# A conditional group of 128 rows ahead of an unconditional fourth group in a mixture-of-experts stage

**Profiler page.** How to read it: one execution, slowest core, us unless ns; L and a number is a source line. 1 busy time by engine, 2 the same in 40 slices (tenths; PEclk the granted TensorE clock), 3 DMA queues, 4 the chain that set the end, 5 groups by cost and what they waited for, 6 DMA issues and landing times. The chain is left out here.

```text
span 2208.6 us, 67119 instructions
## 1 busy us (share of the span) xinstructions
PE 2029.0 (92%) x22711; PEld 1503.7 (68%) x22712; DVE 1663.8 (75%) x3294; ACT 1152.4 (52%) x2826; POOL 1608.2 (73%) x1776
## 2 busy tenths in 40 slices
PE   1899999999999999999419999999999999999997
PEld 1567677767766777766316777777777777777775
DVE  6688999999989999997416676776666677666774
ACT  3355655656556556565214554555555455555553
POOL 7336787778777877777667777777777777777775
PEclk9999999999999999999659999999999999999999
DMA  3101101111011101111017888778887878887875
GB/s 105 38 28 41 39 29 33 34 38 34 29 33 38 34 29 33 38 34 37 25 51 164 167 185 182 159 180 186 180 170 167 184 176 172 183 185 162 176 160 94
DMA packets 141452, 222.72 MB, mean 101 GB/s; under 512 B 32944, under 2 KB 65840, under 8 KB 141360
## 3 DMA queue, kind: packets, MB, share of 16 engines
q0 software_dynamic: 74752, 144.02, 32.9%
q1 hardware_dynamic: 62000, 69.24, 10.2%
q10 hardware_dynamic: 4608, 8.39, 1.0%
HBM read 136.34 MB, written 96.73 MB: 106 GB/s over the span
## 5 line engine op out<-in xcount | busy, mean ns | idle before, releaser
L2132 POOL DMA_INDIRECT out_dram<-y,m_add x300 | 500.3, 1668 | 172.1 <-POOLq L2140 115.4
L2258 PE MATMUL ps<-xh,wh 128*128 128x256 f16 x1752 | 399.1, 273 | 6.4 <-PEq L2270 6.4
L2259 PE MATMUL ps<-xh,wl 128*128 128x256 f16 x1752 | 399.0, 273 | 0.0
L2124 POOL DMA_INDIRECT xg<-z_scratch,slot_t x292 | 294.4, 1008 | 96.5 <-issue 86.8
L627 POOL DMA_INDIRECT slot_scratch<-pair,slots x256 | 286.2, 1118 | 72.4 <-issue 46.6
L2335 ACT ACTIVATE y<-ps,wts_now 128x512 f32<-128x512 f32 x294 | 185.2, 681 | 143.3 <-ACTq L2334 143.2
L2263 PE MATMUL ps<-xl,wh 128*128 128x256 f16 x1752 | 239.0, 273 | 0.0
L2409 DVE SCALAR_TENSOR_TENSOR hx<-ps,s 64x256 f16<-64x256 f32 x146 | 62.2, 426 | 219.4 <-DVEq L2432 218.5
L2258 PEld LDWEIGHTS ps<-xh,wh 128*128 128x128 f16 x1752 | 171.6, 98 | 48.3 <-issue 15.2
L2351 ACT ACTIVATE xh<-ps 128x512 f16<-128x512 f32 x146 | 87.2, 597 | 224.6 <-ACTq L2350 224.6
L2259 PEld LDWEIGHTS ps<-xh,wl 128*128 128x128 f16 x1752 | 171.6, 98 | 33.5 <-issue 0.3
(11 more groups left out here) (341 smaller groups left out, 5237.6 us busy)
## 6 DMA issues: line engine op xcount, KB each, us to landing
wst<-in_L_ffn_w_gate_dram SPq DMA_DIRECT2D x32, 384.0 KB
wst<-in_L_ffn_w_up_dram SPq DMA_DIRECT2D x32, 384.0 KB
xt<-in_x_dram SPq DMA_DIRECT2D x32, 256.0 KB, 2.5
ct<-in_ctx_dram SPq DMA_DIRECT2D x32, 256.0 KB, 2.6
out_dram<-x SPq DMA_DIRECT2D x32, 256.0 KB, 2.1
z_scratch<-zn ACTq DMA_DIRECT2D x32, 256.0 KB
wdst<-in_L_ffn_w_down_dram SPq DMA_DIRECT2D x32, 256.0 KB
out_dram<-y,m_add POOLq DMA_INDIRECT x300, 5.2
```

The source lines that it names most:

```text
L2124: pool.indirect_dma_start(out=xg[b][:, h, :], out_offset=None, in_=z_d[:, :], in_offset=bass.IndirectOffsetOnAxis(ap=rows(h), axis=0)).the ...
L2132: pool.indirect_dma_start(out=acc_d[:, :], out_offset=bass.IndirectOffsetOnAxis(ap=m_add[:, k, h:h + 1], axis=0), in_=y[:, k, h, :], in_of ...
L2258: pe.matmul(ps[:, dst, 0:GROUP], wh[:, j, k, c0:c0 + P], xh[:, k, :], start=(k == 0), stop=False)
L2259: pe.matmul(ps[:, dst, 0:GROUP], wl[:, j, k, c0:c0 + P], xh[:, k, :], start=False, stop=False)
```

**Old kernel.**

| | before |
|---|---|
| time, median of 3 runs | 2210.95 us (2208.6 to 2214.37) |
| time of the profiled execution | 2210.35 us |
| its span | 2208.6 us |
| PE busy (TensorE matmul) | 2029.0 us, 92% |
| DVE busy (VectorE) | 1663.8 us, 75% |
| POOL busy (GpSimd) | 1608.2 us, 73% |
| ACT busy (ScalarE) | 1152.4 us, 52% |
| expert groups: first and last start of their first ScalarE copy | 1150.3 and 2187.9 us |

**Computes.**

```python
x = x.reshape(-1, H)                                  # 4096 x 512
probs = softmax(x @ gate_w); w, sel = top_k(probs, 8); w = w / w.sum(-1)
C = 2 * (4096 * 8 // 32)                              # room for 2048 rows per expert
# pairs (token, expert) sorted by expert; empty slots point at a row of zeros
xg  = x_pad[t_slot].reshape(32, C, 512)
g   = einsum('ech,ehi->eci', xg, w_gate)              # 512 -> 192
u   = einsum('ech,ehi->eci', xg, w_up)
y   = einsum('eci,eih->ech', silu(g) * u, w_down)     # 192 -> 512
out = zeros(4097, 512).at[t_slot].add(w_slot * y)[:4096]
```

**Modification.**

- GpSimd, TensorE, ScalarE and VectorE now run the third and the fourth group (2 and 3) of every expert without a branch.
- An expert with more than 1024 pairs runs a group of 128 rows (its rows 1024 to 1151) between the third and the fourth. It gathers once and has its transposes, splits, gate and up products over 128 rows, but its down products, its scaling and its two scatters are those of a whole group; the second half of the scatter has indices past the last token.
- An expert with more than 1152 pairs then runs a group of 256 rows from row 1152 on; the groups past 1280 follow under branches as before, where there are such.
- The buffers `y` are given out in another order, and the gathers and scatters of GpSimd stand in another order.

```diff
+        spare_rows = sbw("spare_rows", [P, 1], U32)
...
+            HALF_FROM = 4 * GROUP
+            HALF_TO = HALF_FROM + P
...
                 def expert(e):                                  # GpSimd
                     n = pool.value_load(counts[0:1, e:e + 1], min_val=1, max_val=CAP)
-                    with pool.If(n > 2 * GROUP):
-                        gather_group(e, 2, 2)
-                    add_rows(y_buffer(0))
-                    with pool.If(n > 3 * GROUP):
+                    more = e + 1 < ne
+                    gather_group(e, 2, 2)
+                    add_rows(2)
+                    with pool.If(n > HALF_FROM):
+                        gather_half(e)
+                    with pool.If(n <= HALF_FROM):
                         gather_group(e, 3, 3)
                     earlier_experts_added()
-                    add_rows(y_buffer(1))
...
+                    with pool.If(n > HALF_FROM):
+                        gather_group(e, 3, 3)
+                    add_rows(0)
+                    with pool.If(n <= HALF_FROM):
                         if more:
                             gather_group(e + 1, 1, 1)
+                        add_rows(1)
+                    with pool.If(n > HALF_FROM):
+                        if more:
+                            gather_group(e + 1, 0, 0)
+                        add_rows(2)
+                        if more:
+                            gather_group(e + 1, 1, 1)
+                        add_rows(1)
+                        with pool.If(n > HALF_TO):
+                            gather_rest(e)
+                            add_rows(0)
...
-                def gate_up(j):                                 # TensorE
+                def gate_up(j, parts=2):
+                    t = slice(0, parts * P)
...
-                            pe.matmul(ps[:, dst, 0:GROUP], wh[:, j, k, c0:c0 + P], xh[:, k, :], start=(k == 0), stop=False)
+                            pe.matmul(ps[:, dst, t], wh[:, j, k, c0:c0 + P], xh[:, k, t], start=(k == 0), stop=False)
...
-                    def group(g, b):
-                        turn(b)
+                    def group(b, parts=2):
+                        turn(b, parts)
                         down(j, b)
-                        gate_up(j)
-                    group(1, 1)
+                        gate_up(j, parts)
+                    group(1)
                     n = count_of(pe, e)
-                    written_out_groups(pe, n, group)
+                    group(2)
+                    with pe.If(n > HALF_FROM):
+                        group(4, 1)
+                    group(3)
+                    with pe.If(n > HALF_TO):
+                        group(4)
...
-                    with act.Fori(1, NGRP // 2) as two:         # ScalarE
-                        for g in range(2):
-                            with act.If(n > two * (2 * GROUP) + g * GROUP):
-                                group(c0 + two * 4 + 2 * g, y_buffer(2 + g))
+                    group(c0 + 4, 0)
+                    with act.If(n > HALF_FROM):
+                        group(c0 + 8, 2, parts=1, note=note_first)
+                    group(c0 + 6, 1)
+                    with act.If(n > HALF_TO):
+                        group(c0 + 9, 0, note=note_first)
```

More of the change, by code:

```diff
@@ L693, in experts_constants @@
                     pool.memset(wts_now[:, :], 0.0)
+                    pool.iota(spare_rows[:, :].bitcast(mybir.dt.int32), pattern=[[P, 1]], base=TOK, channel_multiplier=1).then_inc(pool_step, 1)
+                    pool.wait_ge(pool_step, 1)
+                    pool.sem_inc(pool_step, -1)
                     for n, t_ in enumerate((rows_now[:, :], m_add[:, 0, :], m_add[:, 1, :], m_add[:, 2, :])):
@@ L2117, in _, with gather @@
             def _(pool):
-                def gather(b, rows):
+                def gather(b, rows, parts=2):
                     pool.wait_ge(rows_free[b], 1)
                     pool.sem_inc(rows_free[b], -1)
-                    for h in range(2):
+                    for h in range(parts):
                         pool.indirect_dma_start(out=xg[b][:, h, :], out_offset=None, in_=z_d[:, :],
@@ L2157, in gather_group, with gather_half, gather_rest @@
                     gather(b, lambda h: slot_t[:, col + h, 0:1])
+                def gather_half(e):
+                    gather(4, lambda h: slot_t[:, e * (CAP // P) + HALF_FROM // P, 0:1], 1)
+                def gather_rest(e):
+                    gather(4, lambda h: slot_t[:, e * (CAP // P) + HALF_TO // P + h, 0:1])
                 def expert(e):
                     n = pool.value_load(counts[0:1, e:e + 1], min_val=1, max_val=CAP)
-                    with pool.If(n > 2 * GROUP):
-                        gather_group(e, 2, 2)
@@ L2163, in expert @@
-                    add_rows(y_buffer(0))
-                    with pool.If(n > 3 * GROUP):
+                    more = e + 1 < ne
[4 more added lines that the diff above has]
+                    with pool.If(n <= HALF_FROM):
                         gather_group(e, 3, 3)
                     earlier_experts_added()
-                    add_rows(y_buffer(1))
-                    more = e + 1 < ne
+                    add_rows(1)
@@ L2169, in expert @@
                     if more:
-                        with pool.If(n <= 4 * GROUP):
+                        with pool.If(n <= HALF_FROM):
                             gather_group(e + 1, 0, 0)
[L2172 to L2185, removed]
+                    with pool.If(n > HALF_FROM):
+                        gather_group(e, 3, 3)
+                    add_rows(0)
+                    with pool.If(n <= HALF_FROM):
                         if more:
                             gather_group(e + 1, 1, 1)
-                        add_rows(y_buffer(4))
@@ L2189, in expert @@
[L2189 to L2194, removed]
+                        add_rows(1)
[5 more added lines that the diff above has]
+                            gather_group(e + 1, 1, 1)
+                        add_rows(1)
+                        with pool.If(n > HALF_TO):
+                            gather_rest(e)
+                            add_rows(0)
+                            with pool.If(n > USUAL * GROUP):
+                                gather_group(e, USUAL, 2)
+                                add_rows(1)
+                            for g in range(USUAL + 1, NGRP):
+                                with pool.If(n > g * GROUP):
+                                    gather_group(e, g, 3)
+                                    add_rows(0)
@@ L2207, in _ @@
                 pool.sem_inc(pool_step, -1)
-                first_scatter(y_buffer(0))
+                first_scatter(2)
                 first_scatter(1)
@@ L2219, in _, with turn @@
                     pe.reg_mov(n_landed[b], 0)
-                def turn(b):
-                    pe.reg_add(n_landed[b], n_landed[b], 32)
+                def turn(b, parts=2):
+                    pe.reg_add(n_landed[b], n_landed[b], 16 * parts)
                     pe.wait_ge(landed[b], pe.snap(n_landed[b], min_val=32, max_val=32 * E * NGRP))
@@ L2252, in down @@
                         pe.matmul(o, hl1[:, t], dh[:, j, 0, :], start=False, stop=True).then_inc(y_ps, 1)
-                def gate_up(j):
+                def gate_up(j, parts=2):
+                    t = slice(0, parts * P)
                     def with_xh(c0, dst):
                         for k in range(KC):
-                            pe.matmul(ps[:, dst, 0:GROUP], wh[:, j, k, c0:c0 + P], xh[:, k, :], start=(k == 0), stop=False)
-                            pe.matmul(ps[:, dst, 0:GROUP], wl[:, j, k, c0:c0 + P], xh[:, k, :], start=False, stop=False)
+                            pe.matmul(ps[:, dst, t], wh[:, j, k, c0:c0 + P], xh[:, k, t], start=(k == 0), stop=False)
+                            pe.matmul(ps[:, dst, t], wl[:, j, k, c0:c0 + P], xh[:, k, t], start=False, stop=False)
                     def with_xl(c0, dst, signal):
                         for k in range(KC):
-                            m = pe.matmul(ps[:, dst, 0:GROUP], wh[:, j, k, c0:c0 + P], xl[:, k, :], start=False,
+                            m = pe.matmul(ps[:, dst, t], wh[:, j, k, c0:c0 + P], xl[:, k, t], start=False,
                                           stop=(k == KC - 1))
@@ L2285, in expert @@
                     gate_up(j)
-                    def group(g, b):
-                        turn(b)
+                    def group(b, parts=2):
+                        turn(b, parts)
                         down(j, b)
-                        gate_up(j)
-                    group(1, 1)
+                        gate_up(j, parts)
+                    group(1)
                     n = count_of(pe, e)
-                    written_out_groups(pe, n, group)
+                    group(2)
[4 more added lines that the diff above has]
+                        group(4)
+                        with pe.If(n > USUAL * GROUP):
+                            group(2)
```

(64 more changed lines are left out.)

**Outcome.** Run time went up by 4.6%.

The changed kernel took 2313.61 us (median of 8 runs, 2309.33 to 2320.74) against 2211.95 us in 8 runs of the kernel before: a ratio of 1.0462, with a 95% interval of 1.0448 to 1.0477. It is slower by 102 us; 2190 us had been forecast.

The account below looks back on a forecast made before the run. TensorE was taken to bound the expert stage, with hardly any idle time. Half groups saving 33 us, less 13 us for experts above 1152 pairs, minus some stalls, plus 3 us for branches, gave 2190 us, between 2170 and 2209.

Parts of the forecast that it names:

- all that removed branches could touch: Expert stage: 15.2 us of issue and 6.4 us of waits for gathers, of which 3 us was counted as gain.
- The count of experts above 1152 pairs: Expert stage: two or three of 18 experts above 1152, from a chance spread of about 28, allowed two to three times.
- break-even: Expert stage: five experts above 1152 pairs, where half groups saved and half groups added were said to cancel.
- The reading of the group count: Expert stage: 146 = 128 + 18 groups, taken as 18 experts with 1025 to 1280 pairs, five groups each.
- the sum: Expert stage: 33 us saved less 13 us paid, minus some stalls, plus 3 us for branches: about 21 us gained.
- The saving of a half group: Experts up to 1152 pairs: gate and up fall 1.6 us, transposes 0.5 us, down products stay: 2.1 us each.
- some stalls: Half groups: an unsized deduction from the gain; whole scaling of 1.26 us was to delay silu by some tenths.
- the bound used: TensorE's gate and up products: a 128-column float16 product in a dense stream costs at most 0.066 us.
- The forecast way to the other side: Expert stage: eight experts exceed 1152, 21 us saved against 41 us paid, 2230 us; slower overall was given 0.12.

**Why the prediction was wrong.**

The forecast was a gain of 21 us, 2190 us; the changed kernel took 2313.61 us, 102 us more than before.

**The main cause: gathers that go out too late.** The change put GpSimd's instructions in a new order. For an expert above 1152 pairs it gathers the rows of the group that TensorE needs next only behind the gathers for the next expert's first two groups and the four scatters that stand among them; for one above 1280 pairs the gathers of the group after it stand behind two more scatters, which wait for a result themselves. TensorE waited for gathered rows eight times, 61.1 us in all (6.4 us before), and after each wait it ran at the lower clock: behind all eight, the eight transposes of a group took 1.97 us in place of 1.04, and the granted clock read 0.50 (1.2 GHz) for the 3.2 us behind one of them. With these gathers issued earlier and nothing else changed, the kernel took 2235.96 us, 77.7 us less, which is over three quarters of the 102 us; with only the gathers behind the five waits of the first kind moved, it took 2269.92 us. The section "The HAM clock gate" of the Trainium skill's page "TensorE: Matmul & The Clock Gate" says that "the default state is throttled, and activity releases the throttle"; the trace agrees, with 1.00 before the wait, 0.50 after it, and 0.86 in the 5 us that followed.

**The step that failed: the wait for gathered rows, put at nothing new.** The prediction took TensorE as the only limit of the stage, read two figures of idle time, 15.2 us of issue and 6.4 us for gathers, as "all that removed branches could touch", and never asked what the new order on GpSimd does to the moment when rows land. A bound engine with hardly any idle time stays bound only while its input comes in time. The order could have been costed from the diff and the trace before. There a scatter takes 1.67 us and a gather 1.01 us, each with about 0.3 us of issue, and a gather lands 4.4 us after its issue (median; the line of that trace's DMA view stands below). In one timeline of that trace ScalarE has a group's result ready at 1502.3 us, and TensorE starts on the next rows at 1504.9 us, 2.6 us later. Two scatters, one gather and the landing of a second come to 3.9 + 1.3 + 4.4 = 9.6 us, an estimate from these figures: some 7 us of waiting each time. The waits measured 6.6 to 9.0 us.

```profile
xg<-z_scratch,slot_t POOLq DMA_INDIRECT x292, 4.4
```

GpSimd's 73% of busy time says nothing on that: it shows the mean and not which instruction stands behind which. The Trainium skill's page "TensorE: Matmul & The Clock Gate" ("Architectural detail: the array is 16× 32×32, not 1× 128×128") says that "GPSIMD is per-Q7 strict FIFO", first in, first out; the trace agrees, as the late gather starts at 1366.84 us, 0.3 us behind the scatter at 1364.76 us (1.77 us long), and not ahead of it.

**The count of experts above 1152 pairs** was guessed at two or three. The trace after shows five, which by the prediction's own arithmetic was break-even. By the distance from group to group each costs 5.51 us of work (5.1 forecast): 27.6 us in place of 13.

**The reading of the group count.** 146 groups were taken as 128 + 18, with no expert below 769 pairs. They are 128 + 17 + 3 - 2: two experts had three groups and now run four. With groups 2 and 3 unconditional and nothing else changed the kernel took 2226.5 us, 13.5 us more than before, a term that the sum did not have. 10.9 us of its trace are the two added groups. The forecast gave 3 us to the removed branches: in that trace twelve of the thirteen experts that had four groups before take 2.1 us less together, which is of the forecast size, but the two added groups outweigh it.

**The saving of a half group** was put at 2.1 us, less "some stalls"; it measured 1.45 us. The products were even cheaper than the bound used (0.056 us, not 0.066), and from the transposes of a half group to those of the next group TensorE took 4.70 us in place of 6.96, 2.26 us less. But ScalarE's scaling and notes stay whole: in one timeline they end at 1355.55 us, ScalarE starts the half group's silu at 1355.74 us, VectorE has the low part at 1357.08 us, and TensorE waits 0.64 us ahead of the next down products. The group behind a half group so takes TensorE 7.76 us, 0.8 us more than others. That ScalarE delays VectorE is read from this timeline; no run changed it. For 12 experts 1.45 us would make 17 us; measured expert by expert, eleven of them gave 13.1 us, and the twelfth lost 6.1 us.

**The sum with the measured terms:** 13.5 us (fourth group always) + 5 x 5.51 us - 12 x 1.45 us = 23.7 us, against 23.0 us measured with the gathers early (2235.96 less 2213.01 for the kernel before in the same session); and 77.7 us of late gathers on top. That 23.7 and 23.0 us agree so closely is partly luck: the 12 experts gave less than the sum says, and those with four groups took 6.6 us less than before, of which the kernel with only the branches removed shows no more than 2.1 us. The forecast way to the other side, 2230 us through more experts above 1152 pairs, named a real mechanism, but even its time is 84 us short, as it too left out the gathers.

**What held:** TensorE bounds the stage where rows are there (6.96 us from group to group in every kernel), a 128-column product costs half of a 256-column one (0.056 against 0.110 us), and the down products stay whole.

**What to carry to other kernels.**

When a change reorders an in-order queue that feeds the limiting engine, write down for every item when its consumer needs it and what stands ahead of it in the queue, above all on the rare branches: eight waits on 5 of 32 experts cost 78 us here. Split a data-dependent branch by the counts as they are, not by their average, and derive those counts from several rows (groups, gathers, notes) before weighing a saving of 1.45 us against a cost of 5.51. A wait of the matmul engine can cost more than its length: here the engine came back at the lower clock after each of the eight waits, and 61.1 us of waiting cost 77.7 us.

**What the runs showed that was not expected.**

- The lower clock behind eight waits of 6.6 to 9 us showed as 21 us of busy time over the same 23021 matmuls (2061.9 against 2041.0 us): about 2.6 us to each wait. The clock fell behind a wait of 2.9 us in the kernel before as well: it read 1.00 during that wait and 0.53 in the 2.2 us behind it.
- A float16 product over 128 columns, with a new weight tile each time, took 0.056 us from start to start, half of the 0.110 us of 256 columns: at this width the cost still goes with the columns.
- With the five first waits taken away, one of the three that were left grew to 11.1 us. In its timeline GpSimd runs scatters and gathers with never more than 0.3 us between them from 2048 us on. ScalarE has the result for the last two scatters ahead of the awaited gathers ready at 2061.49 us, and GpSimd starts on them at 2065.65 us, 4.2 us later; in another of the three experts that distance is 0.4 us. GpSimd was behind with its work there.
